# State-space inputs of a four-layer metaformer: splitting B on 128 partitions, time steps from two row groups, another order of the softplus

**Profiler page.** One profiled execution on the slowest core, in us unless ns is written; L12 is line 12 of the kernel. 1 busy time (PEld: TensorE's weight loads), 2 busy tenths in 40 slices (PEclk: granted clock), 3 DMA queues, 4 the chain that ended last, 5 costly groups with the idle time before them and its releaser, 6 DMA issues. The chain is left out here.

```text
span 1990.8 us, 32682 instructions
## 1 busy us (share of the span) xinstructions
PE 1370.2 (69%) x8868; PEld 992.2 (50%) x8869; DVE 1239.1 (62%) x2817; ACT 777.5 (39%) x1818; POOL 939.3 (47%) x789
## 2 busy tenths in 40 slices
PE   4599648894284566666665528745799465999994
PEld 2489637894131011111112417634699335899994
DVE  5499873234787999999996751177433485422334
ACT  2389523341155434434443323333233134544442
POOL 1100057752100799999993474417475201743552
PEclk7599758997595666777666658955799767899996
DMA  3800213223001444434443002151222303111224
GB/s 127 346 3 1 94 38 85 84 62 100 10 5 13 103 103 101 104 102 102 102 104 124 32 23 66 42 176 50 65 85 63 99 2 125 50 52 36 69 68 129
DMA packets 129644, 156.48 MB, mean 79 GB/s; under 512 B 19370, under 2 KB 94223, under 8 KB 128960
## 3 DMA queue, kind: packets, MB, share of 16 engines
q1 hardware_dynamic: 112400, 124.78, 22.8%
q0 software_dynamic: 17152, 30.60, 4.7%
HBM read 100.50 MB, written 59.11 MB: 80 GB/s over the span
## 5 line engine op out<-in xcount | busy, mean ns | idle before, releaser
L2119 POOL DMA_INDIRECT results<-ex_y,ex_x x280 | 281.4, 1005 | 268.7 <-DVE ex_y L2081 126.1
L2112 POOL DMA_INDIRECT slots<-ex_row,ex_idx x256 | 256.7, 1003 | 234.4 <-DVE ex_idx L1836 131.7
L888 PE MATMUL ps<-xn_cm,ident 64*64 64x512 f32 x1024 | 214.7, 924 | 112.6 <-POOL xn_cm L1011 112.3
L924 ACT ACTIVATE ps<-ss_dt_room,ss_a 128x510 f32 (+1 forms) x256 | 166.0, 680 | 235.9 <-DVE xn_cm L962 138.6
L1535 PEld LDWEIGHTS ps<-ex_w_all,ex_hid 128*128 128x128 f32 x1920 | 232.1, 192 | 6.5 <-issue 1.1
L1535 PE MATMUL ps<-ex_w_all,ex_hid 128*128 x1920 | 233.9, 275 | 0.6 <-DVE ex_y L2081 0.4
L1524 PE MATMUL ps<-ex_xT,ex_w 128*128 128x256 f32 x960 | 231.5, 385 | 0.7 <-DVE ex_xT L2048 0.7
L1011 POOL TENSOR_TENSOR xn_cm<-xn_cm,xn_tm 128x1024 f32<-128x1024 f32 x64 | 150.5, 2352 | 128.3 <-DVE xn_cm L962 128.3
L1746 ACT ACTIVATE ex_hid<-ps,ex_w_all 128x256 f32<-128x256 f32 x320 | 134.4, 471 | 191.8 <-PE ps L1524 190.6
L1524 PEld LDWEIGHTS ps<-ex_xT,ex_w 128*128 128x128 f32 x960 | 176.1, 194 | 20.6 <-DVE ex_xT L2048 1.0
L1011 POOL TENSOR_TENSOR xn_cm<-scan_h,xn_tm 128x1024 f32<-128x1024 f32 x64 | 149.4, 2356 | 15.3 <-PE ps L888 15.2
(11 more groups left out here) (402 smaller groups left out, 2485.5 us busy)
## 6 DMA issues: line engine op xcount, KB each, us to landing
xn_tm<-bc SPq DMA_DIRECT2D x128, 256.0 KB, 4.0
ex_x<-slots SPq DMA_DIRECT2D x142, 129.0 KB, 2.3
slots<-fill SPq DMA_DIRECT2D x18, 924.5 KB, 16.0
ex_row<-results SPq DMA_DIRECT2D x32, 512.0 KB, 6.8
ex_w_all<-in_L_experts SPq DMA_DIRECT2D x24, 578.0 KB, 8.1
scan_b<-bc SPq DMA_DIRECT2D x32, 256.0 KB, 3.7
results<-ex_y,ex_x POOLq DMA_INDIRECT x280, 2.3
results<-fill SPq DMA_DIRECT2D x4, 1024.0 KB, 25.1
```

Source lines behind the costliest of these rows:

```text
L888: last = pe.matmul(y_ps[h][o:o + Q, :], core.ident[r:r + Q, r:r + Q], rows[r:r + Q, h, :], start=False, stop=stop)
L924: last = act.activation(decay[u][:, h, :, 1:HW], src[:, :, 1:HW], ACT.Exp, scale=m.a[:, h, n:n + 1])
L2112: pool.indirect_dma_start(core.slots, bass.IndirectOffsetOnAxis(ap=idx[:, k, g * GJ + j:g * GJ + j + 1], axis=0), row[k][:, g * GJ + j, :] ...
L2119: pool.indirect_dma_start(core.results, bass.IndirectOffsetOnAxis(ap=xbuf[v][:, t, C:C + 1].bitcast(I32), axis=0), ybuf[v][:, t, :], None, ...
```

**Starting point.**

| What | us |
|---|---|
| kernel before, median of 3 runs | 1987.67 |
| the profiled execution, its time | 1992.57 |
| its span in the trace | 1990.8 |
| first activity of the stage (POOL memset of `x_w`) | at 540.34 |
| VectorE's convolution, without a break | 549.93 to 583.46 |
| last bank of `xd` copied out | at 594.91 |
| end of the stage's last instruction (L791) | at 651.57 |
| first instruction of the scan (L930) | at 652.13 |
| table loads of ScalarE from 594.91 to the stage's end | 3 of 1.28 |
| one weight load for the time steps (L707) | 0.18, later 0.33 |
| loads of 256 KB into 128 partitions elsewhere (`scan_b`) | 3.5 to 3.7 to land |
| storing B and C, 256 KB each, from issue to landing | 5.1 |
| stacking `bs`, 128 KB each, from issue to landing | 4.0 |

**Task.**

```python
xz = xs @ in_proj_w.T
xin, z = jnp.split(xz, 2, axis=-1)
xc = jax.lax.conv_general_dilated(...)          # 4 taps, per channel
xc = jax.nn.silu(xc + conv_b[None, :, None]).transpose(0, 2, 1)
xdbl = xc @ x_proj_w.T
dt = xdbl[..., :DT_RANK]                        # 8 columns
Bm = xdbl[..., DT_RANK:DT_RANK + D_STATE]       # 16 columns
Cm = xdbl[..., DT_RANK + D_STATE:]              # 16 columns
dt = jax.nn.softplus(dt @ dt_proj_w.T + dt_proj_b)
A = -jnp.exp(A_log)
def step(h, inp):
    dt_t, B_t, C_t, x_t = inp
    dA = jnp.exp(dt_t[..., None] * A)
    h = dA * h + (dt_t * x_t)[..., None] * B_t[:, None, :]
    y = jnp.einsum('bdn,bn->bd', h, C_t)
    return (h, y)
```

**Patch.** The weights of the time-step rows are loaded twice, so that `xd` holds those rows at partitions 0 to 7 and again at 32 to 39; the eight banks of each projection are taken alternately from the one and the other. B's 16 rows of 4096 are read back from the memory copy as 128 rows of 512, split there, stored as three parts of the same form, and loaded from there as the 48 rows of `bs`. ScalarE reads all sixteen time-step banks first, then takes both exponentials and then both logarithms.

```diff
-        dt_w = buf("dt_w", [DTR, DI])
+        dt_w = buf("dt_w", [32 + DTR, DI])
...
-        room = m.dtx[:, :, :].rearrange("p h t -> p (h t)").bitcast(BF16)
-        parts = [room[:, q * T:(q + 1) * T] for q in range(3)]
+        rest = m.dtx[:, 0, 0:BANK]
+        room = m.dtx[:, 0, BANK:2 * BANK + 2 * BANK].bitcast(BF16)
+        parts = [room[:, q * BANK:(q + 1) * BANK] for q in range(3)]
+        spread_rows = "n (c t) -> (n c) t"
...
-                sp.dma_start(dt_w[:, :], w["L1_dt_wT"]).then_inc(s["w_in"], 16)
+                for at in (0, 32):
+                    sp.dma_start(dt_w[at:at + DTR, :], w["L1_dt_wT"]).then_inc(s["w_in"], 16)
...
-                for at, lo, n in ((0, 0, DTR), (64, DTR, NS), (96, DTR + NS, NS)):
+                for at, lo, n in ((0, 0, DTR), (32, 0, DTR), (64, DTR, NS), (96, DTR + NS, NS)):
                     sp.dma_start(x_w[:, :, at:at + n], w["L1_x_wT"][:, :, lo:lo + n]).then_inc(s["w_in"], 16)
...
                 sp.wait_ge(s["bc_out"], 32)
+                sp.dma_start(rest, core.bc[0:NS, :].rearrange(spread_rows, c=NB)).then_inc(s["b_back"], 16)
                 sp.wait_ge(s["split"], 3)
                 for q in range(3):
-                    sp.dma_start(m.bs[q * NS:(q + 1) * NS, :], parts[q][64:64 + NS, :]).then_inc(s["stacked"], 16)
-                sp.wait_ge(s["stacked"], 48)
+                    sp.dma_start(core.parts[q * NS:(q + 1) * NS, :].rearrange(spread_rows, c=NB), parts[q])\
+                        .then_inc(s["parts_out"], 16)
+                sp.wait_ge(s["parts_out"], 48)
+                sp.dma_start(m.bs[:, :], core.parts).then_inc(s["stacked"], 16)
+                sp.wait_ge(s["stacked"], 16)
...
                 for h in range(HALVES):
-                    for c in turns(pe, NB, 4):
+                    for c in range(NB):
                         if h:
                             pe.wait_ge(s["dt_v"], c + (h - 1) * NB + 1)
-                        pe.matmul(core.ps[:, bass.ds(c * BANK, BANK)], dt_w[:, h * P:(h + 1) * P],
-                                  xd[0:DTR, bass.ds(c * BANK, BANK)], start=True, stop=True).then_inc(s["dt_mm"], 1)
+                        at, r = slice(c * BANK, (c + 1) * BANK), c % 2 * 32
+                        pe.matmul(core.ps[:, at], dt_w[r:r + DTR, h * P:(h + 1) * P], xd[r:r + DTR, at],
+                                  start=True, stop=True).then_inc(s["dt_mm"], 1)
...
                 time_steps(0)
+                time_steps(1)
                 exponential(0)
-                time_steps(1)
+                exponential(1)
                 logarithm(0)
-                exponential(1)
                 logarithm(1)
...
-                rest = xd[64:64 + NS, :]
+                dve.wait_ge(s["b_back"], 16)
                 for q in range(3):
-                    chain(dve.tensor_copy(parts[q][64:64 + NS, :], rest))
-                    if q == 0:
-                        dve.wait_ge(s["bc_out"], 32)
+                    chain(dve.tensor_copy(parts[q], rest))
                     if q < 2:
-                        chain(dve.tensor_tensor(rest, rest, parts[q][64:64 + NS, :], ALU.subtract))
+                        chain(dve.tensor_tensor(rest, rest, parts[q], ALU.subtract))
                 dve.sem_inc(s["split"], 3)
                 for h in range(HALVES):
-                    if h == 1:
-                        dve.wait_ge(s["stacked"], 48)
                     dve.wait_ge(s["dt_v"], (h + 1) * NB)
...
+                dve.wait_ge(s["stacked"], 16)
                 for h in range(HALVES):
                     dve.wait_ge(s["dt_ln"], h + 1)
```

More of the change, by code:

```diff
@@ L624, in state_space_inputs @@
     with stage(nc, core, "ssin", "in_w", "w_in", "cleared", "proj", "proj_out", "conved", "silu", "xproj", "xproj_out", "split",
-               "stacked", "bc_out", "dt_mm", "dt_v", "dt_abs", "dt_exp", "dt_ln", "a_exp", "chain") as (s, buf):
+               "stacked", "bc_out", "b_back", "parts_out", "dt_mm", "dt_v", "dt_abs", "dt_exp", "dt_ln", "a_exp", "chain") as (s, buf):
         in_w = buf("in_w", [C, 4 * P])
         x_w = buf("x_w", [P, HALVES, P])
-        dt_w = buf("dt_w", [DTR, DI])
+        dt_w = buf("dt_w", [32 + DTR, DI])
         vecs = buf("vecs", [P, HALVES, 4 + 1 + 1])
@@ L692, in _ @@
                                   start=True, stop=True).then_inc(s["proj"], 1)
-                pe.wait_ge(s["w_in"], 128)
+                pe.wait_ge(s["w_in"], 160)
                 for g in range(2):
@@ L703, in _ @@
                 for h in range(HALVES):
-                    for c in turns(pe, NB, 4):
+                    for c in range(NB):
                         if h:
                             pe.wait_ge(s["dt_v"], c + (h - 1) * NB + 1)
-                        pe.matmul(core.ps[:, bass.ds(c * BANK, BANK)], dt_w[:, h * P:(h + 1) * P],
-                                  xd[0:DTR, bass.ds(c * BANK, BANK)], start=True, stop=True).then_inc(s["dt_mm"], 1)
+                        at, r = slice(c * BANK, (c + 1) * BANK), c % 2 * 32
+                        pe.matmul(core.ps[:, at], dt_w[r:r + DTR, h * P:(h + 1) * P], xd[r:r + DTR, at],
+                                  start=True, stop=True).then_inc(s["dt_mm"], 1)
             @block.scalar
             def _(act):
-                act.wait_ge(s["w_in"], 128)
+                act.wait_ge(s["w_in"], 160)
                 act.wait_ge(s["cleared"], 2)
@@ L754, in _ @@
                 chain = Chain(dve, s["chain"])
-                dve.wait_ge(s["w_in"], 128)
+                dve.wait_ge(s["w_in"], 160)
                 for n, (h, g) in enumerate(steps[:2 * HALVES]):
@@ L2279, in metaformer @@
         core.bc = nc.dram_tensor("bc", (2 * NS, T), F32).ap()
+        core.parts = nc.dram_tensor("parts", (3 * NS, T), BF16).ap()
         core.last_stage = (ExitStack(), {})
```

**Forecast.** The prediction took a chain through ScalarE and VectorE as the bound, with VectorE splitting B on 16 partitions. Its sum was 1987.7 - 8.9 (tail) + 1.3 (second weight loads) = 1980.1 us, range 1976.5 to 1985.

**After the run.**

| What | before | after |
|---|---|---|
| median of 5 runs, us | 1988.15 (1987.41 to 1993.2) | 1979.59 (1977.1 to 1982.77) |
| the profiled execution, its time | 1992.57 | 1981.49 |
| its span in the trace | 1990.8 | 1979.7 |
| stage begins (memset of `x_w`) | 540.34 | 540.13 |
| last bank of `xd` copied out | 594.91 | 596.44 |

A forecast was written before the change was run, and what follows sets the result against it.

The forecast's parts named there:

- The new chain of the tail: ScalarE and VectorE behind the split: absolute values, exponential, table load, logarithm, four passes end near 642.7, 8.9 us earlier.
- The way back of B from memory: Load of B onto 128 partitions ahead of VectorE's split: about 3.6 us, as for the other 256 KB loads.
- The three casts and two subtractions: VectorE's split of B on 128 partitions: passes shrink to about an eighth, some 2.3 us, ending near 607.4.
- The time steps from two row groups: TensorE's sixteen time-step banks: tiles on different rows overlap, halving 24.3 us to 12.2, ending near 607.5.
- all sixteen banks are out by about 612: Condition on the time-step banks in the tail: the 8.9 us gain holds only if they are out by then.
- ScalarE's readings: ScalarE's copying out of the time-step banks: sixteen readings of 0.69 us, ending near 606.3.
- the case without overlap: TensorE's time steps: row groups do not overlap but weight loads stay hidden; time about 1988 us.
- The case of exposed weight loads: TensorE's time steps: no overlap, 32 loads of 0.33 us exposed, some 11 us later, about 1998 us; slower: 0.05.
- one table load of 1.3 us: ScalarE in the tail, between the second exponential (3.6 us) and the first logarithm (3.6 us): one load, 1.3 us.
- The cost at the start: Stage start: extra loads of x_w (0.87 us) and dt_w (0.36) delay ScalarE's first reading and VectorE's convolution by 1.3 us.
- The parts' way through memory: Store and load of B's split parts: about 12 us from 607.4, hidden behind the softplus chain.

**Why the prediction was right.**

The forecast was 1980.1 us and the kernel took 1979.59. That it came within 0.5 us is in part luck, as the kernel before alone had medians of 1988.15 and 1990.26 us in two sessions. The saving is the firmer test: in the traces the stage became 7.6 us shorter, as forecast, of which 9.3 us were saved behind the second projection (8.9 forecast) and 1.7 us lost ahead of its end (1.3 forecast). The main cause of the gain is that VectorE's split of B, which was the work everything behind it waited for, left the path early: the first absolute value of the softplus now starts 12.1 us after the last bank of `xd`, the tile with the time-step rows, B and C, is copied out (608.51 less 596.44), where it started 20.2 us after it (615.08 less 594.91). With the old split put back and all else of the change kept, the kernel took 1990.71 us, against 1990.26 for the kernel before in the same session: no gain at all. With the split alone changed it took 1983.94 us, a ratio of 0.9969 (0.9957 to 0.9982).

**The new chain of the tail.** The forecast said that from the end of the split the time is two absolute values, an exponential, one table load, a logarithm and four passes of VectorE, and that this saves 8.9 us. The trace shows just this chain, and it saved 9.3 us (56.66 to 47.32 us from the last bank of `xd` to the end of the stage, here called the tail). The terms inside it were off in both directions. The way back of B from memory was put at 3.6 us and took 2.6 from issue to landing. The three casts and two subtractions were said to shrink to an eighth and were put at 2.3 us, though an eighth of the 15.7 us on 16 partitions is 2.0; they took 2.8 (605.56 to 608.36), since a cast took 0.43 us and not 0.29, a subtraction 0.69 and not 0.55. One sum on the way is 0.1 us too high (616.3 and 8.5 are 624.8, not 624.9), which changes nothing.

**The time steps from two row groups.** The forecast was that tiles on different rows overlap and that 24.3 us become 12.2. The four quadrants that it took this from differ in rows and in columns, so they did not show it for two groups of rows over the same 128 columns. The overlap is shown by taking both kinds with the same order and the same split: with one row group TensorE needed 24.07 us and the kernel 1988.76 us, and at equal clock a bank took 0.86 us (higher clock) and 1.71 us (lower clock) with one row group, 0.43 and 0.85 us with two. So the halving was right; that 9.9 us came out and not 12.2 is the clock, which in that stretch was 0.71 of full and not 0.58: 22 of the 32 weight loads came at the faster pace, where it had been 9 in the kernel before. This agrees with the Trainium skill, TensorEngine Tiling, section Key Properties, by which different tiles can load weights and multiply in parallel. The Trainium skill, same page, section PSUM Bottleneck, says that after a fourfold speedup of TensorE the copying out of PSUM may become the bottleneck. With the twofold speedup here the trace shows this only for the stretch at the higher clock, where ScalarE's 0.60 us a bank is slower than TensorE's 0.43; at the lower clock TensorE needs 0.85, and ScalarE waited 0.50 us for its last two banks.

**How the three parts hang together.** The forecast said that the gain holds only if all sixteen banks are out by about 612; they were out at 607.95. It had ScalarE's readings end at 606.3, ahead of the 607.5 at which it had TensorE deliver the last bank, which cannot be: in the trace TensorE ended at 606.41 and ScalarE 1.5 us later. With 612 as the limit this slip changed nothing. It also put the case without overlap at about 1988 us, which is what the kernel with one row group measured (1988.76). From `xd` on, the split alone saved 5.5 us, the row groups on top of it 2.4 (51.12 to 48.72), and the new order on top of both 1.4 (48.72 to 47.32). The row groups and the order without the split saved nothing (56.71 against 56.66), the split and the order without the row groups 0.6 (56.04). So the new order by itself is no gain: with one row group, behind the new split, the kernel took 1988.76 us with it and 1983.94 us without it, and the tail was 4.9 us longer with it (56.04 and 51.12), while with two row groups it was 1.4 us shorter. The 2.4 and the 1.4 us are the weak figures: each is the difference of two single traces, the intervals of the ratios overlap, and 1.8 of the 2.4 us are no more than TensorE's 26.08 us in the trace of the split alone against 24.31 in the kernel before. The case of exposed weight loads, 1998 us, did not come about.

**The order of exponentials and logarithms.** The forecast counted one table load of 1.3 us on the chain in place of three in the tail; the load took 1.28 us. That the order is worth only 1.4 us is because the loads it takes away ran beside VectorE's passes: with the old order put back VectorE waited no more than 0.97 us for the second logarithm. The Trainium skill, ScalarE: Activation LUTs, section Table sets: the hidden batching unit, asks to batch calls by table set and lists a set with both functions. The loads in the kernel before stood at each switch between exponential and logarithm (three of 1.28 us), which a shared set, once loaded, would not need; no run here tried one.

**The cost at the start.** The forecast was 1.3 us for the second loads of the weights (its two terms, 0.87 and 0.36, add up to 1.2). VectorE's convolution started 1.19 us later in this trace. Over the six traces it starts 9.98 to 10.78 us into the stage with the second loads (four kernels, mean 10.34) and 9.59 and 9.85 without, so the cost is nearer to 0.6 us and the term was too large. A further 0.5 us of the later `xd` is TensorE's own: its last four banks of the second projection took 9.07 us and not 8.52. With the split alone, without second loads, these took 10.13 us and `xd` was as late (56.45 us into the stage).

**The parts' way through memory.** It was put at about 12 us behind the split and took 7.4 (608.44 to about 615.8: three stores that land in 1.8 us, then a load issued at 611.18 that lands in 4.6). It is hidden, as forecast: the wait for it stands ahead of the pass at 625.96.

What is left between the stage's 7.6 us and the 8.6 us of the medians is within the scatter: the interval of the ratio runs from 7.6 to 13.1 us (0.38% and 0.66% of 1988.15).

**What to carry to other kernels.**

A pass over 16 partitions costs VectorE as much as one over 128 of the same length (4.42 and 4.43 us here), so a small tensor with long rows is worth respreading even through memory, if an engine that others wait for works on it: 2.6 us for the way back turned 15.7 us of work into 2.8 (three casts and two subtractions). Before taking a part of such a change by itself, follow the path with that part gone: here the faster TensorE and the new order were worth 3.8 us behind the new split and nothing without it, and the new order without the faster TensorE cost 4.9 us. Table loads count only where the engine that loads is the one waited for.

**What the runs showed that was not expected.**

The time of a transfer went with its form more than with its bytes. The three parts, 128 KB each, landed in memory in 1.8 us as 128 rows of 512, where the same bytes, stacked from 16 partitions into 16 others, took 4.0 us in the kernel before; 256 KB came back in 2.6 us as 128 rows, where the store from 16 partitions took 5.1. The direction and the number of transfers in flight differ as well, and no run here takes them apart.

TensorE's pace in one and the same loop differed between executions, and it was seen only where TensorE was waited for. The 32 instructions of the time steps from one row group took 24.31, 26.08 and 24.07 us in three kernels. The windows of the kernel with the split alone, in three stretches (length, then busy time of PE, PEld, DVE, ACT and POOL, granted clock, DMA share, GB/s):

```profile
537.94:594.39 56.45, 46.73 (x96) 19.92 (x96) 38.26 (x24) 28.21 (x39) 8.16 (x6) 0.88 0.04 9
594.39:620.76 26.37, 26.08 (x32) 9.81 (x32) 7.09 (x7) 13.17 (x16) 0.00 (x0) 0.54 0.34 60
620.76:645.51 24.75, 0.00 (x0) 0.00 (x0) 22.21 (x6) 15.39 (x7) 0.00 (x0) 0.50 0.00 0
```

and of the kernel after:

```profile
540.13:596.44 56.31, 46.64 (x96) 19.97 (x96) 38.25 (x24) 28.34 (x39) 8.16 (x6) 0.86 0.05 9
596.44:606.41 9.97, 9.91 (x32) 3.75 (x32) 0.82 (x3) 8.31 (x14) 0.00 (x0) 0.71 0.58 79
606.41:643.76 37.35, 0.00 (x0) 0.00 (x0) 28.40 (x11) 16.91 (x7) 0.00 (x0) 0.50 0.09 21
```

The granted clock is 0.86 to 0.88 of full (2.4 GHz) on average ahead of the time steps and 0.50 (1.2 GHz) behind them; it falls within them, and how many banks still run at the faster pace differs: in the kernel before the first four readings of ScalarE came 0.85 to 1.00 us apart and the rest of that half 1.71, with the split alone only the first two came closer (1.07). What set the moment of the fall was not examined.
